# One matmul for the three parts of V of a head, with the parts summed on VectorE

## What was changed

`attend` issues one matmul for the three parts of V of a head, of 51 columns, into a region of 51 columns of PSUM; only the key tiles and the two parts of the probabilities are still accumulated there. Eight heads fill 408 of the 512 columns of a bank, so PSUM is emptied after every four pairs: VectorE sums the three parts into a new SBUF tile `osum`, and takes the reciprocals and products from it. The next group of four pairs waits for the two sums.

```diff
+VP = 3 * VW
+HB = NPAIR // 2
+    osum = sb("osum", [P, 2, 2 * HB, VW], F32)
 def attend(m):
-    if hp == 0 and b:
-        pe.wait_ge(g["avt_n"], 2 * b)
+    if m % HB == 0 and m:
+        pe.wait_ge(g["osums"], 2 * (m // HB))
...
     for j, prob in enumerate((pth, ptl)):
-        for i in range(3):
-            mm = pe.matmul(OB[:, qt, h * VW:(h + 1) * VW],
-                           prob[m % 3][:, a, blk * P:(blk + 1) * P],
-                           vs[:, 2 * b + kt, h, i, :],
-                           start=(h == 0 and kt == 0 and j == 0 and i == 0),
-                           stop=True, skip_group_check=True)
+        o = h % (2 * HB)
+        mm = pe.matmul(OB[:, qt, o * VP:(o + 1) * VP],
+                       prob[m % 3][:, a, blk * P:(blk + 1) * P],
+                       vs[:, 2 * b + kt, h].rearrange("p i w -> p (i w)"),
+                       start=(o == 0 and kt == 0 and j == 0),
+                       stop=True, skip_group_check=True)
-def divide_rows(b):
-    dve.wait_ge(g["av_ready"], NPAIR * (b + 1))
-    o4 = OB[:, :, 0:NH * VW].rearrange("p q (h w) -> p q h w", w=VW)
-    dve.reciprocal(rinv[:, b], o4[:, :, :, DH]).then_inc(g["rin"], 1)
-    ...
+def divide_heads(n):
+    b, hs = n // 2, slice(n % 2 * 2 * HB, (n % 2 + 1) * 2 * HB)
+    dve.wait_ge(g["av_ready"], HB * (n + 1))
+    for q in range(2):
+        parts = OB[:, q, 0:2 * HB * VP].rearrange("p (h i w) -> p h w i", i=3, w=VW)
+        dve.tensor_reduce(osum[:, q], parts, AX.X, ALU.add).then_inc(g["osums"], 1)
+    dve.wait_ge(g["osums"], 2 * n + 2)
+    dve.reciprocal(rinv[:, b, :, hs], osum[:, :, :, DH]).then_inc(g["rin"], 1)
+    dve.wait_ge(g["rin"], n + 1)
+    for q in range(2):
+        dve.tensor_tensor(avn[:, 2 * b + q, :].rearrange("p (h d) -> p h d", h=NH)[:, hs],
+                          osum[:, q, :, 0:DH],
+                          rinv[:, b, q, hs].unsqueeze(2).to_broadcast([P, 2 * HB, DH]), ALU.mult
+                          ).then_inc(g["avt_n"], 1)
...
 # in the loop over the steps on VectorE, ahead of the other stages of the step
+m = step - LAG - AV_LAG
+if 0 <= m < NB * NPAIR and m % HB == HB - 1:
+    divide_heads(m // HB)
```

More of the change, by code:

```diff
@@ L58 @@
 BIAS_X = 4
-AT = {"divide": 0, "transpose": 1, "low": 2, "project": 2, "residual": 3, "deviation1": 3, "LN2": 4, "scales": 5,
+AT = {"transpose": 1, "low": 2, "project": 2, "residual": 3, "deviation1": 3, "LN2": 4, "scales": 5,
       "round": 6, "turn": 8, "context": 9, "residual2": 9, "stats3": 10, "deviation2": 10, "LN3": 12,
       "transpose3": 12, "low3": 13, "logits": 13, "softmax": 14, "top": 15, "weights": 16}
-AT_BEFORE_LAST = {"divide": 0, "transpose": 1, "low": 2, "project": 2, "residual": 3, "deviation1": 3, "LN2": 4,
+AT_BEFORE_LAST = {"transpose": 1, "low": 2, "project": 2, "residual": 3, "deviation1": 3, "LN2": 4,
                   "scales": 5, "round": 6, "turn": 8, "context": 9, "residual2": 9, "stats3": 10,
@@ L68 @@
                   "top": 16, "weights": 17}
-AT_LAST = {"divide": 0, "transpose": 1, "low": 2, "project": 1, "residual": 3, "deviation1": 3, "LN2": 3,
+AT_LAST = {"transpose": 1, "low": 2, "project": 1, "residual": 3, "deviation1": 3, "LN2": 3,
            "scales": 5, "round": 7, "turn": 8, "context": 9, "residual2": 10, "stats3": 10, "deviation2": 11,
@@ L235, in decoder_layer @@
         names = ("ah al atp av_ready avt_n bias_x cab car cev cs1 cs2 cs3 cs4 csb csc csf ctp down down0 e_ready ers "
-                 "exs fin ftp gate ghi glo hhi hlo hmul lg lmxs mng mnl mtp pff ph16 phh pj pl16 pll prb qam qev "
+                 "exs fin ftp gate ghi glo hhi hlo hmul lg lmxs mng mnl mtp osums pff ph16 phh pj pl16 pll prb qam qev "
                  "qs1 qs2 qs3 qs4 qsb qsc qsf qtp reps rev rev2 rin rp rtp rwt s_max s_ready silu t_ready tmul "
@@ L1152, in _ @@
                     take(M0, "al", b + 1)
-                    pe.wait_ge(g["avt_n"], 2 * b + 2)
+                    pe.wait_ge(g["avt_n"], 4 * b + 4)
                     for t in range(2):
@@ L1197, in _ @@
                     pe.wait_ge(g["yzero"], 3)
-                    pe.wait_ge(g["avt_n"], 2 * NB)
+                    pe.wait_ge(g["avt_n"], 4 * NB)
                     output_zero(pe, 0)
@@ L1308, in _ @@
                     quant_scales(dve, wam, W_FLOOR, "car", "csf", "csc", 1)
-            def divide_rows(b):
-                dve.wait_ge(g["av_ready"], NPAIR * (b + 1))
-                o4 = OB[:, :, 0:NH * VW].rearrange("p q (h w) -> p q h w", w=VW)
-                dve.reciprocal(rinv[:, b], o4[:, :, :, DH]).then_inc(g["rin"], 1)
-                dve.wait_ge(g["rin"], b + 1)
-                for q in range(2):
-                    dve.tensor_tensor(avn[:, 2 * b + q, :].rearrange("p (h d) -> p h d", h=NH),
-                                      o4[:, q, :, 0:DH],
-                                      rinv[:, b, q].unsqueeze(2).to_broadcast([P, NH, DH]), ALU.mult
+            def divide_heads(n):
+                b, hs = n // 2, slice(n % 2 * 2 * HB, (n % 2 + 1) * 2 * HB)
+                dve.wait_ge(g["av_ready"], HB * (n + 1))
+                for q in range(2):
+                    parts = OB[:, q, 0:2 * HB * VP].rearrange("p (h i w) -> p h w i", i=3, w=VW)
[7 more added lines that the diff above has]
+                                      rinv[:, b, q, hs].unsqueeze(2).to_broadcast([P, 2 * HB, DH]), ALU.mult
                                       ).then_inc(g["avt_n"], 1)
@@ L1400, in weights_rows @@
                 route(dve, b, "weights")
-            stages = {"divide": divide_rows, "low": low_rows, "residual": residual_rows, "LN2": ln2_rows,
+            stages = {"low": low_rows, "residual": residual_rows, "LN2": ln2_rows,
                       "scales": scale_rows, "round": round_rows, "low3": low3_rows,
@@ L1445, in _ @@
                     round_step(dve, cw[:, e2, :], cm[:, e2, :], "cs2", "cs3", e + 1)
+                m = step - LAG - AV_LAG
+                if 0 <= m < NB * NPAIR and m % HB == HB - 1:
+                    divide_heads(m // HB)
                 if step < TAIL:
-                    run(step, ("divide", "residual", "LN2", "scales", "round", "residual2", "stats3", "softmax",
+                    run(step, ("residual", "LN2", "scales", "round", "residual2", "stats3", "softmax",
                                "top", "weights"))
```

## The program it belongs to

```python
Q, K, V = (split_heads(Xn @ W + b) for W, b in ((Wq, bq), (Wk, bk), (Wv, bv)))
scores = jnp.einsum('bhqd,bhkd->bhqk', Q, K) / jnp.sqrt(jnp.float32(D_HEAD))
scores = jnp.where(causal, scores, -jnp.inf)
A = jax.nn.softmax(scores, axis=-1)
AV = jnp.einsum('bhqk,bhkd->bhqd', A, V)          # -> (B, S, 256)
x = x + AV @ Wo + bo
x = x + xattn(_layernorm(x), ctx_2048)            # quantised, 256 x 256 per batch row
x = x + ffn(_layernorm(x))                        # router, top 8 of 32 experts
```

## Where the time went without the edit

| | before |
|---|---|
| median of 3 runs | 442.58 us |
| the profiled execution: its span (the three runs gave 443.15, 442.58 and 440.75 us) | 439.9 us |
| TensorE busy | 367.2 us (83%) |
| VectorE busy | 238.6 us (54%) |
| GpSimd busy | 231.9 us (53%) |
| ScalarE busy | 163.7 us (37%) |
| L1084, matmuls of `attend` | 1,152 of 17 columns in two groups of 576 records, 32.0 and 31.7 us |
| chain that ended last | TensorE 60%, VectorE 22%, issue 6%, ScalarE 4%, GpSimd 4% |

### Its profile

One profiled execution on the slowest core, in us unless ns is written; L12 is line 12 of the kernel. 1 busy time (PEld: TensorE's weight loads), 2 busy tenths in 40 slices (PEclk: granted clock), 3 DMA queues, 4 the chain that ended last, 5 costly groups with the idle time before them and its releaser, 6 DMA issues.

```text
span 439.9 us, 7408 instructions
## 1 busy us (share of the span) xinstructions
PE 367.2 (83%) x2807; PEld 291.1 (66%) x2807; DVE 238.6 (54%) x500; ACT 163.7 (37%) x296; POOL 231.9 (53%) x210
## 2 busy tenths in 40 slices
PE   0281875789999989844796899899999999999996
PEld 0171654457877777843584678688888888888884
DVE  4771669674558866696868333235334234234235
ACT  2220732267856647612242322223232232232231
POOL 2441336977668886682664022565654654654530
PEclk9998898899999975855899599999999999999999
DMA  8300000007000000000740044190909063410002
GB/s 251 104 1 0 0 1 0 3 3 208 14 4 4 4 4 1 3 2 6 229 130 0 2 148 122 39 235 32 220 1 241 10 164 87 107 37 0 0 0 97
DMA packets 30079, 27.67 MB, mean 63 GB/s; under 512 B 18424, under 2 KB 26016, under 8 KB 30048
## 3 DMA queue, kind: packets, MB, share of 16 engines
q1 hardware_dynamic: 29552, 26.48, 22.6%
q10 hardware_dynamic: 496, 0.76, 0.8%
HBM read 25.93 MB, written 1.18 MB: 62 GB/s over the span
## 4 chain that ended last, share of the span: by engine, by line
PE 60%; DVE 22%; issue 6%; ACT 4%; POOL 4%; DMA 2%; SPq 1%; DVEq 0%; POOLq 0%; ACTq 0%
PE ps L459 43%; PE ps L1084 3%; DVE zs L1248 3%; PE ps L1039 2%; DMA wraw<-in_L_attn_Wo 2%; PE ps L1060 2%; PE ps L995 2%; PE ps L1043 2%; DVE prob L600 2%; DVE gh L623 2%; PE ps L1192 2%; PE ps L996 1%; PE ps L1063 1%; DVE mx L1421 1%; DVE pl L1300 1%
## 5 line engine op out<-in xcount | busy, mean ns | idle before, releaser
L459 PE MATMUL ps<-zth,gh 128*128 128x512 f32 x192 | 77.6, 404 | 0.7 <-issue 0.7
L459 PE MATMUL ps<-zth,gl 128*128 128x512 f32 x192 | 76.5, 398 | 0.0
L459 PE MATMUL ps<-ztl,gh 128*128 128x512 f32 x192 | 76.1, 396 | 0.0
L655 DVE TENSOR_TENSOR hf<-ps,tg 128x512 f32<-128x512 f32 x36 | 24.9, 692 | 86.6 <-POOL tg L365 86.6
L330 POOL TENSOR_TENSOR gl<-wstage,gh 128x768 fp32r<-128x768 f32 x24 | 45.0, 1877 | 49.8 <-DVE gh L623 49.8
L800 POOL TENSOR_TENSOR ptl<-pt,pth 128x384 f16<-128x384 f32 x64 | 58.7, 941 | 14.5 <-ACT pth L887 14.4
L365 POOL TENSOR_TENSOR tg<-sg,wb 128x512 f32<-128x512 f32 x36 | 47.0, 1310 | 24.3 <-ACT sg L445 24.3
L445 ACT ACTIVATE sg<-ps 128x512 f32<-128x512 f32 x36 | 21.5, 597 | 67.1 <-PE ps L459 67.1
L459 PEld LDWEIGHTS ps<-zth,gh 128*128 128x128 f32 x192 | 37.1, 193 | 8.7 <-issue 1.1
L459 PEld LDWEIGHTS ps<-zth,gl 128*128 128x128 f32 x192 | 36.8, 192 | 8.8
L459 PEld LDWEIGHTS ps<-ztl,gh 128*128 128x128 f32 x192 | 36.9, 192 | 8.0
(11 more groups left out here) (153 smaller groups left out, 706.4 us busy)
## 6 DMA issues: line engine op xcount, KB each, us to landing
wb<-routing_t SPq DMA_DIRECT2D x12, 384.0 KB, 4.7
wstage<-in_L_ffn_w_gate SPq DMA_DIRECT2D x16, 192.0 KB, 4.6
wstage<-in_L_ffn_w_up SPq DMA_DIRECT2D x16, 192.0 KB, 5.0
wstage<-in_L_ffn_w_down SPq DMA_DIRECT2D x8, 384.0 KB, 5.6
wb<-routing_t SPq DMA_DIRECT2D x12, 256.0 KB, 4.9
wb<-routing_t SPq DMA_DIRECT2D x20, 128.0 KB, 3.9
wb<-routing_t SPq DMA_DIRECT2D x8, 192.0 KB, 3.2
xs<-in_x SPq DMA_DIRECT2D x4, 256.0 KB, 7.5
```

What stands on the lines that cost most here:

```text
L459: mm = pe.matmul(dst, a, b, start=first and k == 0 and j == 0, stop=last and k == n - 1 and j == 2, skip_group_check=True)
L655: dve.tensor_tensor(hf[:, j, hs], ps[:, 2 + h, :], tg[:, j, hs], ALU.mult).then_inc(g["hmul"], 1)
```

## Forecast, written ahead of the run

TensorE was taken to bound the first steps and VectorE the later ones, by 180 to 200 us. A gain of 7 less 3.5 us gave 3.5 us, so 439 us, with 432 to 445.5 us for 8 times in 10.

## Timing with the edit

The edit cost 0.63% of the run time.

The kernel with the change takes 445.17 us (median of 16 runs, 443.18 to 446.84), the one before 442.36 us (16 runs, 439.39 to 445.21). The ratio is 1.0063, with a 95% interval of 1.0042 to 1.0083: 2.8 us slower by the medians, where the forecast was 3.5 us faster. The profiled execution has a span of 442.3 us, against 439.9 us.

What follows compares the result with a forecast made beforehand.

Steps and rivals of the forecast that it cites:

- A matmul of 51 columns costs what one of 17 does: In `attend` on TensorE: 12 matmuls replace 36, 0.90 to 0.30 us; some 0.5 us if columns add to the load.
- About 16 of the 32 pairs lie on the chain of waits: TensorE saves 0.4 to 0.6 us per pair, 13 to 19 us; about 16 pairs on the chain give 6 to 9 us.
- A group of VectorE's new work costs 1.85 us: Sums, reciprocal and two half-size products on VectorE: eight groups, 15 us, against 4.8 us before, so 10 us more.
- only what falls where VectorE sets the pace counts: Of the 10 us more on VectorE, 3 to 4 us count, in stretches where VectorE sets the pace.
- The wait for the sums hides: The next group's wait for the sums hides behind the transposed scores and the scores between.
- The way named for the other side: Nearly all VectorE work lands on its chain, 120 to 200 us, 8 us; only 4 us won: 446.5 us.

## Review

### Why the prediction was wrong

The forecast was 439 us, 3.5 us faster; measured were 445.17 against 442.36 us, 2.8 us slower. That lies inside the stated range of 432 to 445.5 us, at its slow end, and on the other side of the kernel before. The main cause is VectorE: the sums and the more frequent, slower products cost more time than the shorter matmuls of `attend` save, mostly from about 129 us on, where VectorE was full already. With the three matmuls of 17 columns put back and VectorE's new work kept, the kernel took 451.49 us, 8.6 us over before. With the matmuls of 51 columns and neither the sums nor the split into eight groups (a kernel that leaves the low parts of V out of its result) it took 434.92 us, 8.5 us under before. Between that kernel and the changed one lie 11.2 us by the ratios.

- A matmul of 51 columns costs what one of 17 does, so that `attend` falls from 0.90 to 0.30 us: right, it went to 0.31 us.
- About 16 of the 32 pairs lie on the chain of waits, which makes 6 to 9 us, entered as 7: right in the main. Without VectorE's new work the short matmuls were worth 8.5 us.
- A group of VectorE's new work costs 1.85 us, eight of them 10 us more than before: too low, by the products. The two sums took 1.06 us, close to the 1.1 us of the estimate. That left 0.75 us for the reciprocal and the two products, which took 0.25 and 1.17 us, so a group took 2.5 us and the new groups 15.5 us more than the old. Alone a pair of products takes 0.49 us; with both operands in SBUF while GpSimd works it takes up to 1.91 us. With the reciprocals moved to PSUM each pair took 0.48 or 0.49 us and the kernel 443.27 us, 2.1 us less.
- Of the added VectorE work only what falls where VectorE sets the pace counts, 3 to 4 of 10 us: this is the step that failed. Some 11 of 15.5 us counted. With the three matmuls put back it was 8.6 of 11.8 us, the same share of over two thirds, where the forecast had one third. Six of the eight groups of the changed kernel start at 129.7 us or later. In the trace before, VectorE was already busy 3.86 and 3.95 of 4 us between 132 and 140 us, so the place was read rightly and its price was not. In single executions, beside the kernel without sums, the changed one lost 1.2 us up to pair 25, where two groups lie, 2.4 us in the next step alone, and 9.4 us by the end. Only the 1.2 us can be charged to the cover that the change itself took away by making `attend` shorter: with the long matmuls the same two groups cost nothing.
- The wait for the sums hides: nearly. TensorE waited 2.3 us for them, in four waits, where the forecast had nothing.
- The way named for the other side was that nearly all of VectorE's work lands on its chain, 8 us, and only 4 us are won, which gave 446.5 us. Its direction and its reason are what happened. Both of its terms were too small, 8.5 us won and 11.2 us lost, so that its time comes so close to the 445.17 us measured is partly luck.

The steps between the kernel without sums and the changed one were taken one at a time, by ratios of 442.4 us. A small copy and a wait after every four pairs added 2.2 us. The 16 sums in place of the copies, together with products that read the sums from SBUF in place of PSUM, added 6.9 us, for 7.1 us of sums and 2.2 us of longer products. Splitting the reciprocals and products into eight groups added 2.2 us. The first two of these are uncertain by about 4 us each and the last by about 2, so how the 11.2 us divide between the sums and the products is not settled.

The TensorE clock does not explain the slowdown by its early fall. It fell some 25 us earlier than before, after a wait of 3.3 us for VectorE, and that was worth about 1.2 us in place: with extra matmuls in the gap the clock stayed at 1.00 there, fell at 157 us instead, and the kernel took 447.03 us, no faster. But the clock may well carry a part of the 2.8 us. Over 26 runs of the kernel before, the mean granted clock went from 0.898 to 0.928, and the time fell with it by about 1.8 us for each 0.01. The 16 runs of the changed kernel averaged 0.903, those 26 0.912. An estimate by that line puts about 1.7 us on the lower clock and leaves the changed kernel 1 us slower at the same clock; the kernel with three matmuls put back stays 5.8 us over it, the one without sums 7.0 us under. Waits for VectorE can lower the mean clock just as a low clock can lengthen the time, and no kernel held the clock through all the low stretches, so how the loss divides between VectorE's delay and the clock that follows it stays open.

### What to carry to other kernels

Before you charge work to a second engine, look at its busy time stretch by stretch. Where it is already full, charge all of the work that will fall there, and count how many of the new instructions do: here six of eight groups did, and over two thirds of the added work came through to the time, where a third had been forecast. Then ask what the chain will be once the first engine has become shorter: with `attend` long two groups were hidden entirely, and with 0.6 us less per step the same two cost 1.2 us. When a step of an in-order queue stands ahead of something that another engine waits for, it delays that engine by its whole duration. When an intermediate moves from PSUM to SBUF, cost the instructions that read it beside what GpSimd does at that time, and not by their size.

### What the runs showed of the hardware

- A matmul of 51 columns costs the same 25 ns as one of 17 at a granted clock of 1.00, with a weight load of 128 x 128 in front of each.
- A VectorE product of 128 x 128 float32 took 0.28 to 0.29 us with one operand in PSUM in all 16 cases, and 0.28 to 1.04 us with both in SBUF. Of the eight pairs with both in SBUF, the two beside an idle GpSimd took 0.49 us, and the six beside a GpSimd product 0.60 to 1.91 us. The sums that read PSUM took 0.56 to 0.58 us throughout.
- The granted clock fell from 1.00 to 0.50 after a wait of 3.3 us on TensorE with hardly a matmul, and stayed low for 10 us of nearly gapless work. Filled with 2.9 us of matmuls into unused columns, the same gap kept it at 1.00, but the next fall came about 5 us earlier and lasted 24 us in place of 14, so that the low stretches between 130 and 182 us came to 24 us either way.
